# A gathering convolution kernel: VectorE adds half of the products that TensorE transposed and summed

### What does this kernel compute?

```python
offset = conv3x3(x, w_off)                       # 18 or 27 channels a pixel
py, px = y + ky + offset_y, x + kx + offset_x    # for each of the 9 taps
for dy in (0, 1):
    for dx in (0, 1):                            # the four pixels around (py, px)
        wgt = (1 - abs(py - iy)) * (1 - abs(px - ix))   # 0 outside of the image
        acc = acc + wgt * x[:, iy, ix]           # a gather
z = einsum("bckhw,ock->bohw", acc * mask, w_dcn) # 32 channels x 9 taps -> 32
...
x = x + relu(bn(z))                              # L0
out = gelu(bn1(deform(gn(x), w_om1, w_dcn1)))    # C1
x = x + gelu(bn2(deform(out, w_om2, w_dcn2)) + gn(x))   # C2
```

### What was edited?

Of the rows or products of a group, VectorE adds the last ones onto the first, in place, and TensorE transposes what is left: 5 of 10 rows in the strips of C2, 8 of 15 in the half-strips of C1, 5 of 9 products in the dense tiles of pairs 1 to 3. Pair 0 keeps nine. A semaphore is put between the products and each addition, and TensorE waits for the addition.

```diff
-WY = 10
+WY, KEPT = 10, 5
...
-WY1, BELOW1 = 15, 6
+WY1, KEPT1, BELOW1 = 15, 8, 6
...
+        def shifts(seg):
+            return 5 if seg.p else 9
...
-                        for sft in range(9):
+                        for sft in range(shifts(dense.seg)):
...
                 def reduce_half(half, im, gr):
-                    pe.wait_ge(weighted1, 3 * (at + 1))
-                    for w in range(WY1):
+                    pe.wait_ge(folded1, at + 1)
+                    for w in range(KEPT1):
...
                 def reduce(now, b, gr):
-                    pe.wait_ge(weighted, 36 * (now.s.first + now.k) + 9 * b + 3 * gr + 3)
-                    for w in range(WY):
+                    pe.wait_ge(folded, 12 * (now.s.first + now.k) + 3 * b + gr + 1)
+                    for w in range(KEPT):
...
+                def fold_rows(now, b, gr):
+                    dve.wait_ge(weighted, 36 * (now.s.first + now.k) + 9 * b + 3 * gr + 3)
+                    rows_ = PRODS[gr]
+                    nc.vector.tensor_tensor(out=rows_[:, 0:WY - KEPT, :], in0=rows_[:, 0:WY - KEPT, :], in1=rows_[:, KEPT:WY, :],
+                                            op=ALU.add).then_inc(folded, 1)
...
                         on.weight_rows(now, b, 0)
                         on.scale(main, m, q, b)
+                        on.fold_rows(now, b, 0)
...
                         on.weight_rows(now, b, 1)
                         on.halve(main, m, b)
+                        on.fold_rows(now, b, 1)
...
                         on.weight_rows(now, b, 2)
                         on.sum_up(main, m, b)
+                        on.fold_rows(now, b, 2)
...
+                def fold_half(half, im, gr):
+                    at = 6 * half.i + 3 * im + gr
+                    rows_ = PRODS1[half.seg.p][at % 2]
+                    dve.wait_ge(weighted1, 3 * (at + 1))
+                    nc.vector.tensor_tensor(out=rows_[:, 0:WY1 - KEPT1, :], in0=rows_[:, 0:WY1 - KEPT1, :], in1=rows_[:, KEPT1:WY1, :],
+                                            op=ALU.add).then_inc(folded1, 1)
...
                         on.weight_half(half, im, 2)
                         on.weight_half(half, im, 3)
+                        on.fold_half(half, im, 0)
...
                         on.weight_half(half, im, 6)
                         on.halve(main, m, b + 1)
+                        on.fold_half(half, im, 1)
                         on.weight_half(half, im, 7)
+                        on.weight_half(half, im, 8)
                         on.sum_up(main, m, b + 1)
-                        on.weight_half(half, im, 8)
+                        on.fold_half(half, im, 2)
...
                         for gr in range(GROUPS):
                             on.weight_window(dense, b, gr)
+                            if gr:
+                                on.fold_window(dense, b, gr - 1)
+                        on.fold_window(dense, b, GROUPS - 1)
...
-                    last.then_inc(prod, 1)
+                    last.then_inc(multiplied if step.seg.p else prod, 1)
+
+                def fold_window(step, b, gr):
+                    if step.seg.p:
+                        dve.wait_ge(multiplied, 12 * (step.i - DENSE) + 3 * b + gr + 1)
+                        nc.vector.tensor_tensor(out=PROD[gr][:, 0:4, :], in0=PROD[gr][:, 0:4, :], in1=PROD[gr][:, 5:9, :],
+                                                op=ALU.add).then_inc(prod, 1)
```

More of the change, by code:

```diff
@@ L231, in build_program @@
         prod = sem("prod")
+        multiplied = sem("multiplied")
         prod_used = sem("prod_used")
@@ L246, in build_program @@
         weighted = sem("weighted")
+        folded = sem("folded")
         xt_psum = sem("xt_psum")
@@ L264, in build_program @@
         weighted1 = sem("weighted1")
+        folded1 = sem("folded1")
         xt1_psum = sem("xt1_psum")
@@ L1103, in consume_dense @@
                             pe.wait_ge(prod, 12 * step.i + 3 * b + gr + 1)
-                            for sft in range(9):
+                            for sft in range(shifts(step.seg)):
                                 last = nc.tensor.matmul(RED[b % 2][0:TPG * C, gr * 128:(gr + 1) * 128],
                                                         PROD[gr][:, sft, :], IDENT[:, :],
-                                                        start=(sft == 0), stop=(sft == 8), is_transpose=True)
+                                                        start=(sft == 0), stop=(sft == shifts(step.seg) - 1), is_transpose=True)
                             last.then_inc(prod_used, 1)
@@ L1129, in reduce_beside @@
                         pe.wait_ge(prod, 12 * dense.i + 3 * b + gr + 1)
-                        for sft in range(9):
+                        for sft in range(shifts(dense.seg)):
                             last = nc.tensor.matmul(RED[1][0:TPG * C, gr * 128:(gr + 1) * 128],
                                                     PROD[gr][:, sft, :], IDENT[:, :],
-                                                    start=(sft == 0), stop=(sft == 8), is_transpose=True)
+                                                    start=(sft == 0), stop=(sft == shifts(dense.seg) - 1), is_transpose=True)
                         last.then_inc(prod_used, 1)
@@ L1181, in reduce_half @@
                     at = 6 * half.i + 3 * im + gr
-                    pe.wait_ge(weighted1, 3 * (at + 1))
-                    for w in range(WY1):
+                    pe.wait_ge(folded1, at + 1)
+                    for w in range(KEPT1):
                         last = nc.tensor.matmul(RED[1][0:TPG * C, gr * 128:(gr + 1) * 128],
                                                 PRODS1[half.seg.p][at % 2][:, w, :], IDENT[:, :],
-                                                start=(w == 0), stop=(w == WY1 - 1), is_transpose=True)
+                                                start=(w == 0), stop=(w == KEPT1 - 1), is_transpose=True)
                     last.then_inc(prod_used, 1)
@@ L1302, in reduce @@
                         pe.wait_ge(main.samp_ready, unit(now, b, 1) + 1)
-                    pe.wait_ge(weighted, 36 * (now.s.first + now.k) + 9 * b + 3 * gr + 3)
-                    for w in range(WY):
+                    pe.wait_ge(folded, 12 * (now.s.first + now.k) + 3 * b + gr + 1)
+                    for w in range(KEPT):
                         last = nc.tensor.matmul(RED[1][0:TPG * C, gr * 128:(gr + 1) * 128],
                                                 PRODS[gr][:, w, :], IDENT[:, :],
-                                                start=(w == 0), stop=(w == WY - 1), is_transpose=True)
+                                                start=(w == 0), stop=(w == KEPT - 1), is_transpose=True)
                     last.then_inc(prod_used, 1)
@@ L2255, in consume_dense @@
                             on.weight_window(step, b, gr)
+                            if gr:
+                                on.fold_window(step, b, gr - 1)
                             k = GROUPS * b + gr - TENTS_AT
@@ L2258, in consume_dense @@
                                 on.tents(k, *prep)
+                        on.fold_window(step, b, GROUPS - 1)
                         if b == 0:
```

### What did one profiled run look like?

One profiled execution on the slowest core, in us unless ns is written; L12 is line 12 of the kernel. 1 busy time (PEld: TensorE's weight loads), 2 busy tenths in 40 slices (PEclk: granted clock), 3 DMA queues, 4 the chain that ended last, 5 costly groups with the idle time before them and its releaser, 6 DMA issues. The chain is left out here.

```text
span 7152.9 us, 125383 instructions
## 1 busy us (share of the span) xinstructions
PE 6098.4 (85%) x47333; PEld 4836.0 (68%) x47333; DVE 4838.5 (68%) x11336; ACT 2208.1 (31%) x3376; POOL 5049.2 (71%) x4765
## 2 busy tenths in 40 slices
PE   6987888886887877888886888889989998998997
PEld 6876667765666766666764655567767776776775
DVE  7986777866676766677874554556767666765765
ACT  1222222222222222222222322234444443443442
POOL 0007777767787777777777777767777777777776
PEclk9998889987888987889986888889999998998998
DMA  4323333324322323333322222233323333332332
GB/s 146 99 84 111 97 98 106 108 80 125 93 93 88 104 83 95 93 92 92 106 86 75 81 71 67 63 95 89 90 79 99 89 82 92 91 86 76 91 86 73
DMA packets 364107, 653.45 MB, mean 91 GB/s; under 512 B 112008, under 2 KB 270744, under 8 KB 355608
## 3 DMA queue, kind: packets, MB, share of 16 engines
q0 software_dynamic: 152064, 311.73, 15.7%
q1 hardware_dynamic: 211480, 333.92, 15.0%
HBM read 599.16 MB, written 46.15 MB: 90 GB/s over the span
## 5 line engine op out<-in xcount | busy, mean ns | idle before, releaser
L877 POOL DMA_INDIRECT G<-table,IDX x4752 | 5035.1, 1060 | 2058.4 <-issue 1948.0
L2243 DVE TENSOR_TENSOR ARENA<-ARENA 128x288 f32<-128x288 f32 x3744 | 1428.2, 449 | 163.9 <-PE RED L1105 116.9
L2058 DVE TENSOR_TENSOR G<-G,W 128x1152 f32<-128x1152 f32 x460 | 625.6, 1360 | 618.5 <-DMA G<-table,IDX 616.9
L1105 PE MATMUL RED<-IDENT,ARENA 128*96 128x128 f32 x7344 | 902.5, 284 | 84.8 <-DVE ARENA L2243 84.3
L1497 ACT ACTIVATE SAMP<-RED 96x384 f32<-96x384 f32 x688 | 335.1, 487 | 1980.6 <-PE RED L1315 842.7
L1105 PEld LDWEIGHTS RED<-IDENT,ARENA 128*96 128x96 f32 x7344 | 835.5, 131 | 137.1 <-issue 126.1
L1296 PE MATMUL BTP<-PAD,ARENA 80*128 x2304 | 758.2, 453 | 71.8 <-DVE ARENA L2051 37.2
L1043 PE MATMUL OFFC<-PAD,ARENA 128*54 128x128 f32 (+1 forms) x10944 | 789.6, 306 | 27.5 <-ACT PAD L1397 15.4
L1043 PEld LDWEIGHTS OFFC<-PAD,ARENA 128*54 128x54 f32 (+1 forms) x10944 | 699.6, 139 | 142.2 <-issue 111.1
L1492 ACT ACTIVATE SAMP<-RED 96x384 f32<-96x384 f32 x528 | 257.2, 487 | 1691.9 <-PE RED L1193 775.0
L1174 PE MATMUL BTP<-X 80*128 80x480 f32 x960 | 492.2, 637 | 144.0 <-ACT X L1441 75.9
(11 more groups left out here) (215 smaller groups left out, 7832.5 us busy)
## 6 DMA issues: line engine op xcount, KB each, us to landing
ARENA<-wtab SPq DMA_DIRECT2D x208, 800.0 KB
G<-table,IDX POOLq DMA_INDIRECT x4752
ARENA<-xo SPq DMA_DIRECT2D x96, 720.0 KB
X<-xo SPq DMA_DIRECT2D x80, 360.0 KB
table<-TB SPq DMA_DIRECT2D x64, 384.0 KB, 2.8
X<-x SPq DMA_DIRECT2D x3, 3200.0 KB, 18.4
out<-X SPq DMA_DIRECT2D x20, 320.0 KB
wtab<-TB SPq DMA_DIRECT2D x16, 384.0 KB, 3.2
```

The costliest lines, as they stand in the source:

```text
L877: pool.indirect_dma_start(G[:, b, k, :], None, tables[seg.table], bass.IndirectOffsetOnAxis(ap=IDX[:, q, b * TAPS + k:b * TAPS + k + 1], a ...
L1105: last = nc.tensor.matmul(RED[b % 2][0:TPG * C, gr * 128:(gr + 1) * 128], PROD[gr][:, sft, :], IDENT[:, :], start=(sft == 0), stop=(sft == ...
L2058: nc.vector.tensor_tensor(out=slots, in0=slots, in1=WEIGHTS[q][:, b * TAPS:(b + 1) * TAPS, :].rearrange("p k s -> p (k s)").unsqueeze(2).t ...
L2243: last = nc.vector.tensor_tensor(out=PROD[gr][:, :, j * C:(j + 1) * C].rearrange("p (dy dx) c -> p dy dx c", dy=3), in0=win[:, gr:gr + 3, ...
```

### What were the times without the change?

| what | value |
|---|---|
| median of 3 runs | 7140.21 us (7135.81 to 7142.99) |
| the profiled execution | 7154.72 us, span 7152.9 us |
| TensorE matmul busy | 6098.4 us, 85% |
| VectorE busy | 4838.5 us, 68% |
| GpSimd busy | 5049.2 us, 71% |
| ScalarE busy | 2208.1 us, 31% |
| granted TensorE clock | 0.894 of full speed |

### What was expected?

The prediction took GpSimd's gathers to bound the kernel: about 1095 us of additions at 0.14 add about 150 us to the chain, and nothing comparable comes off, giving 7290 us, range 7190 to 7420.

### Did it help?

New time over old: 1.0511, so slower.

With the change the kernel takes 7504.48 us (median of 10 runs, 7484.84 to 7524.51); the kernel before, run beside it, took 7141.6 us. The ratio is 1.0511, with a 95% interval of 1.0489 to 1.0532: 5.1% slower, 363 us.

A forecast was written before the change was run, and what follows sets the result against it.

The forecast's parts named there:

- GpSimd's gathers pace the kernel: Where the change acts: gathers and their issue gaps fill 599.5 of 600 us in the strips, 573.9 beside the dense tiles.
- the transposes removed would give next to nothing: TensorE, all changed groups: 8304 transposes go, but hardly any of their time is on the path that sets the end.
- the 1020 us expected: TensorE time of the 8304 removed transposes, at 0.123 us each.
- the additions would take about 1095 us of VectorE: VectorE: 1752 additions of 0.55, 0.65 or 0.86 us, 515 + 376 + 205 us.
- the additions hold up gathers because they read SBUF twice: GpSimd: gathers lengthen beside VectorE work with both operands in SBUF, 1.48 us against 0.94; about 150 us in all.
- 0.14 us of gather time for each microsecond of additions: GpSimd: assumed rate at which additions lengthen gathers; 1095 us of additions add about 150 us to the chain.
- between the sparse and dense rows: Where the prediction took its 0.14 rate from: profile rows with little and with much VectorE work beside the gathers.
- VectorE has room for the additions: VectorE: it can take about 1095 us more on average, less so beside the dense tiles; cost expected on GpSimd instead.

### Why was the prediction wrong?

The prediction's direction, its bottleneck and the mechanism it named were right; its size was not. It gave 7290 us with 7190 to 7420; the kernel took 7504.48 us, 363 us more than before instead of 150.

- That GpSimd's gathers pace the kernel, and not TensorE with its 85% of busy time, held. The gathers' busy time rose from 5035.1 to 5330.0 us and GpSimd's waits for VectorE's sums from 110.1 to 156.6 us; with 8.7 us of issue that is 350 us, and the profiled spans differ by 350.6 us.
- That the transposes removed would give next to nothing held, nearly: with 8304 transposes cut and no addition made the kernel took 7092.1 us, 0.8% less than before. TensorE's busy time fell by 286 us with the change, not by the 1020 us expected.
- That the additions would take about 1095 us of VectorE held: 936 of 547 ns, 576 of 651 ns and 240 of 848 ns are 1090 us.
- That the additions hold up gathers because they read SBUF twice held, and the price, 0.14 us of gather time for each microsecond of additions or 150 us, was a little low. After the change 453 of the 604 gathers that began under an addition were held, that is, took over 1.0 us instead of 0.95; beyond 0.948 us they took 175 us, or 0.16 us for each microsecond of additions. With work of one SBUF operand and with additions of two at the same places the kernel took 7305.57 and 7494.87 us, which puts the second operand at 190 us, or 0.17. That the rate came so near is in part luck: the prediction took it "between the sparse and dense rows", and no row shown there gives it.
- The step that failed is that VectorE has room for the additions, so that their time itself costs nothing. With one-operand work of about the same length put in place of the additions, none of the 559 gathers that began under it was held, and the kernel still took 7305.57 us, against 7092.1 us with nothing in that place: about 230 us, by the ratios to the kernel before that ran beside each. Waits for VectorE's sums grew by 117 us and gathers by 118 us. The other two, 190 us for the second operand less 60 us for the transposes, add up to about 7270 us, inside the range; it is this term that carried the time out of it. All gathers together grew by 294.9 us, 0.27 us for each microsecond of additions, since the operations that were there before held them longer too.

The main cause of the 5.1% is VectorE's added work itself, in two parts that the runs separate. About 230 us come with its time: without additions the kernel took 0.9917 of the time before, with one-operand work at their places 1.0242. About 190 us more come with their second SBUF operand, which holds up gathers: 7494.87 us with two operands at the same places, nearly the 7504.48 us of the change. The cut transposes give about 60 us back. One caution on the pair: the one-operand operation is a maximum over neighbours and writes half as many elements, so not the operand count alone differs. Additions that took one operand from PSUM, which are the same operation at the same length (548 ns for 384 elements), bear it out: 0 of 428 gathers were held under them, and the gathers took 5112.9 us in all, near the 5122.7 us of the one-operand work.

No run shows TensorE's clock as a cause. Its mean granted clock fell from 0.894 to 0.807 after the change, but with all transposes made again beside the additions it was 0.90 and the last gather ended at 7499.8 us, no earlier than the 7486.5 us of the change. With fewer transposes and no additions it was 0.835, and the kernel was faster than before. In all of these TensorE's work changes along with its clock; no run changes the clock alone.

The Trainium skill states the operand rule, on the page "SBUF — State Buffer", section "Who interferes with whom": a VectorE instruction with two SBUF inputs contends with a GpSimd instruction that reads SBUF, and one with at most one SBUF input, outside the 2-port perf modes, doesn't. The traces agree, with 453 of 604 gathers held under additions and 0 of 559 under the one-operand work; a gather takes its indices from IDX, a tile in SBUF.

What stays open: why, with one-operand work added, the operations that were there before hold the gathers 118 us more. By the operation under way at a gather's start, window products and the weighting, halving and summing of gathered values hold about 577 us there, against about 472 us without additions; the window products alone hold about 272 against 155 us. It is not that more of them follow one another without a gap: single ones aside, such sequences were nearly all of 3, 6 or 7 operations there, of 3, 9 or 10 without additions. Yet a gather held under a window product stood through 1.6 operations on average, against 1.2. That gathers began at other places in the sequences would fit; no run isolates it. How the waits for sums divide between the additions' time and TensorE's wait for them isn't separated either.

### What carries over to other kernels?

Look for the engine whose instructions and issue gaps fill the span, not for the one with the largest busy share: here GpSimd filled 599.5 of 600 us, between 5400 and 6000 us before the change, while TensorE was busy for 558.60 us, the first number behind the comma in this row.

```profile
5400.00:6000.00 600.00, 558.60 (x4064) 437.55 (x4063) 399.07 (x878) 257.76 (x321) 461.86 (x454) 0.92 0.32 88
```

Before work is moved to VectorE beside gathers that GpSimd issues, count how many gathers begin under operations with two operands in SBUF, and price each by the rest of the operation; operations with an operand in PSUM held hardly any (0 of 841 before, 6 of 819 after). Then price the work's time as well: VectorE was busy for 68% of the span before, and work of one SBUF operand, which held no gather itself, still cost about 230 us. An experiment with equally long work that lacks the suspected property, as here the second operand, separates the two.

### What did the runs show of the hardware?

- A gather that isn't held took 948 ns on average, before and after the change (the mean of all that took up to 1.0 us). Of those that took longer, 1173 of 1186 before and 1581 of 1592 after ended 0.81 to 0.83 us after the end of a VectorE operation. Of those that didn't, 513 of 3566 and 487 of 3160 did so, as VectorE operations end often.
- A gather can stand through a whole sequence of VectorE operations with two SBUF operands: one took 4.75 us, over seven window products and three additions, each of which began before the one ahead of it had ended. Before the change 105 gathers took over 2 us, after it 98; what grew was the number between 1.4 and 2.0 us, from 238 to 613.
- An operation with one operand in PSUM held 0 of 841 gathers before the change and 0 of 428 as an addition; a reduction with one SBUF operand 0 of 559. Under the row weightings that read PSUM, 6 of 819 gathers were held after the change, all with an operation of two SBUF operands that began 0.27 us after the gather.
- With two SBUF operands, which one begins first mostly decides: 1085 of 1106 gathers before and 1430 of 1445 after were held by an operation that began at least 0.04 us ahead and lasted past 0.185 us after their start, 1 of 205 and 43 of 562 by one that lasted as long but began later than 0.02 us before them.
